# A new hand-over from attention to the depthwise convolution: idle TensorE products, a first shift in four pieces, and the last image's squares on other engines

**Profiler page.** How to read it: one execution, slowest core, us unless ns; L and a number is a source line. 1 busy time by engine, 2 the same in 40 slices (tenths; PEclk the granted TensorE clock), 3 DMA queues, 4 the chain that set the end, 5 groups by cost and what they waited for, 6 DMA issues and landing times.

```text
span 523.7 us, 10806 instructions
## 1 busy us (share of the span) xinstructions
PE 497.8 (95%) x3486; PEld 437.9 (84%) x3486; DVE 426.6 (81%) x1134; ACT 325.4 (62%) x841; POOL 204.7 (39%) x110
## 2 busy tenths in 40 slices
PE   2899899999999999999999997999999999999995
PEld 2578688787878887787888776989999999999995
DVE  4876977887787788778777548599999999999995
ACT  1457366556646655664665454477888888887860
POOL 3101552464265346426533545333341624334230
PEclk9999999999999999999999998699999999999998
DMA  7632022022102202220000000117253452725335
GB/s 248 162 104 81 1 82 80 2 81 82 48 33 80 80 3 77 80 69 12 1 1 1 1 15 22 35 21 218 72 153 110 110 152 69 216 71 153 111 111 151
DMA packets 52804, 41.88 MB, mean 80 GB/s; under 512 B 12146, under 2 KB 46526, under 8 KB 52766
## 3 DMA queue, kind: packets, MB, share of 16 engines
q1 hardware_dynamic: 52780, 41.57, 27.8%
HBM read 24.63 MB, written 17.05 MB: 80 GB/s over the span
## 4 chain that ended last, share of the span: by engine, by line
PE 85%; DVE 7%; issue 2%; DMA 2%; ACT 1%; SPq 1%; POOL 1%; DVEq 0%; POOLq 0%
PE bank L956 19%; PE bank L1061 11%; PE bank L1063 10%; PE bank L1062 9%; PE bank L939 9%; PE bank L1024 6%; PE bank L888 5%; PE bank L991 5%; PE bank L1001 3%; PE bank L1015 3%; PE bank L901 2%; PE bank L980 1%; PE bank L984 1%; DVE yT L862 1%; DVE band L690 1%
## 5 line engine op out<-in xcount | busy, mean ns | idle before, releaser
L505 ACT ACTIVATE band<-bank,edge 128x192 f32<-128x192 f32 x488 | 154.1, 531 | 40.3 <-PE bank L1063 31.4
L1061 PE MATMUL bank<-yT,band 128*128 (+1 forms) x512 | 106.6, 291 | 4.5 <-POOL yT L467 3.4
L467 POOL TENSOR_TENSOR yT<-yT,soft_room 128x2048 f32 (+3 forms) x18 | 67.5, 3751 | 109.9 <-DMA soft_room<-shift_rows 109.1
L1063 PE MATMUL bank<-yT,band 128*128 (+1 forms) x512 | 101.0, 280 | 0.0
L1062 PE MATMUL bank<-yT,band 128*128 (+1 forms) x512 | 97.7, 273 | 0.0
L423 POOL TENSOR_TENSOR band<-yT 128x2048 f32 (+1 forms) x14 | 50.4, 3600 | 116.4 <-ACT yT L518 116.4
L956 PE MATMUL bank<-nt_room,band 128*128 128x256 f32 x352 | 84.6, 380 | 0.5 <-ACT yT L518 0.5
L1061 PEld LDWEIGHTS bank<-yT,band 128*128 128x128 f32 x512 | 79.6, 196 | 6.5 <-issue 5.2
L1062 PEld LDWEIGHTS bank<-yT,band 128*128 128x128 f32 x512 | 79.9, 197 | 0.0
L1063 PEld LDWEIGHTS bank<-yT,band 128*128 128x128 f32 x512 | 79.8, 197 | 0.0
L862 DVE TENSOR_TENSOR yT<-yT,weights 128x512 f32 x64 | 74.8, 1170 | 0.0
(11 more groups left out here) (115 smaller groups left out, 727.1 us busy)
## 6 DMA issues: line engine op xcount, KB each, us to landing
out<-yT SPq DMA_DIRECT2D x15, 1024.0 KB, 5.8
yT<-in_x SPq DMA_DIRECT2D x10, 1024.0 KB, 5.5
band<-in_x SPq DMA_DIRECT2D x5, 1024.0 KB, 5.5
weights<-table_rows SPq DMA_DIRECT2D x16, 256.0 KB, 3.5
soft_room<-shift_rows SPq DMA_DIRECT2D x16, 128.0 KB, 6.2
band<-in_x SPq DMA_DIRECT2D x2, 512.0 KB, 4.5
out<-yT SPq DMA_DIRECT2D x2, 512.0 KB, 3.8
taps<-book_wide SPq DMA_DIRECT2D x12, 24.5 KB
```

The source lines that it names most:

```text
L467: return pool.tensor_tensor(own, own, shifts[:, u, chans, images].rearrange("p c b -> p b c").unsqueeze(3) .to_broadcast([P, images.stop - ...
L505: ins = nc.scalar.activation(dst, src, ACT.Copy, scale=keep)
L1061: T.matmul(dst[:, c, :, :], band[:, par, CB + ch, :], src, start=True, stop=False)
L1063: ins = T.matmul(dst[:, c, :, 0:HG - 1], band[:, par, ch, :], src[:, :, 1:HG], start=False, stop=True)
```

**Starting point.**

- time, median of 3 runs: 524.68 us (523.31 to 525.08)
- time of the profiled execution: 525.85 us
- its span in the trace: 523.7 us
- mean granted TensorE clock: 0.984
- TensorE (PE) busy: 497.8 us, 95%
- VectorE (DVE) busy: 426.6 us, 81%
- ScalarE (ACT) busy: 325.4 us, 62%
- GpSimd (POOL) busy: 204.7 us, 39%
- TensorE in the chain that ended last: 85%

**Reference program.**

```python
def _gn(v, G=32, eps=1e-05):
    g = v.reshape(B_, G, C_ // G, H_, W_)
    m = jnp.mean(g, axis=(2, 3, 4), keepdims=True)
    s = jnp.var(g, axis=(2, 3, 4), keepdims=True)
    return ((g - m) / jnp.sqrt(s + eps)).reshape(v.shape)

def _L0_conv_ref(embedx, W_qkv, b_qkv, W_proj, b_proj):
    p = jnp.einsum('oc,bchw->bohw', W_qkv, embedx) + b_qkv[None, :, None, None]
    ph = p.reshape(b, NUM_HS, DIM_1H, hw)          # q = k = v = ph
    att = jax.nn.softmax(jnp.einsum('bhdn,bhen->bhde', ph, ph) * hw ** (-0.5), axis=-1)
    out = jnp.einsum('bhde,bhen->bhdn', att, ph).reshape(b, c, h, w)
    return jnp.einsum('oc,bchw->bohw', W_proj, out) + b_proj[None, :, None, None]

def _L1_conv_ref(x, codebook, bias):
    weight = (codebook[_IDX] * _SIGNS)[:, None, :, :]     # 256 x 1 x 7 x 7
    out = lax.conv_general_dilated(x, weight, window_strides=(1, 1), padding=((3, 3), (3, 3)),
                                   feature_group_count=256)
    return out + bias[None, :, None, None]

x = x + _L0_conv_ref(_gn(x), ...)
x = x + _L1_conv_ref(_gn(x), ...)
```

**Change tried.**

- Behind the fills for block 1 and ahead of the first product of block 0, TensorE makes six products of `ones` with `ones` into a PSUM bank that block 0 then overwrites.
- The shift of block 0 is made for 15 images in four pieces of one quad (before: two pieces of two quads). The last image's shift still follows the first piece. TensorE waits for the piece of each quad, so `y_ready` counts four for block 0.
- Of the last image's squares, quarter 2 goes from VectorE to GpSimd, and quarter 3 from VectorE to ScalarE, which squares it directly from the PSUM bank. GpSimd's last-image shift no longer waits for VectorE; quad 2 of the convolution waits for ScalarE's square, as it uses that bank.
- GpSimd's shift of block 1 waits until the scales have been written (`r2_ready`); before, it followed the power directly.

```diff
--- before.py
+++ after.py
@@ -70,7 +70,8 @@
 QUARTERS = [(h, q) for h in range(CH) for q in range(2)]
 NEAR = 8
 FILLS = NEAR // 2
-WARM_UP = (11, 12)
+WARM_UP = (11, 12, 6)
+FIRST_PIECES = CB // QUAD
 FILL_AFTER = (1, 3, 5, 7)
 FIRST_FILL_AFTER = (4, 5, 6, 7)
 
@@ -380,7 +381,7 @@
             with sp.Fori(0, NBLK // 2 - 1) as it:
                 for u in range(2):
                     k = it * 2 + u
-                    sp.wait_ge(y_ready, k + 2)
+                    sp.wait_ge(y_ready, k + FIRST_PIECES)
                     load_shifts(k + 2, u)
                     sp.wait_ge(sum_ready, k * (CB // QUAD) + CB // QUAD)
                     load_tables(k + 2, u)
@@ -454,7 +455,7 @@
             pool.wait_ge(squared, B - 1)
             pool.tensor_tensor(sq[:, :, 0:HG // 2], sq[:, :, 0:HG // 2], sq[:, :, HG // 2:HG], ALU.add).then_inc(sq_ready, 1)
 
-            for j in range(2):
+            for j in range(3):
                 pool.wait_ge(x1_out, (B - 1) * 4 + j + 1)
                 own = yT[:, B - 1, :, 2 * j:2 * j + 2]
                 ins = pool.tensor_tensor(sq_last[:, :, 2 * j:2 * j + 2], own, own, ALU.mult)
@@ -468,13 +469,15 @@
                                           .to_broadcast([P, images.stop - images.start, chans.stop - chans.start, HG]), ALU.add)
 
 
-            shift(0, 0, slice(0, B - 1), slice(0, CB // 2))
+            quads = [slice(q * QUAD, (q + 1) * QUAD) for q in range(CB // QUAD)]
+            shift(0, 0, slice(0, B - 1), quads[0])
             pool.wait_ge(sq_ready, B)
             pool.wait_ge(x1_out, B * 4)
-            pool.wait_ge(last_squared, 2)
             shift(0, 0, slice(B - 1, B)).then_inc(y_ready, 1)
-            shift(0, 0, slice(0, B - 1), slice(CB // 2, CB)).then_inc(y_ready, 1)
+            for quad in quads[1:]:
+                shift(0, 0, slice(0, B - 1), quad).then_inc(y_ready, 1)
             power(B)
+            pool.wait_ge(r2_ready, 1)
             shift(0, 1).then_inc(y_ready, 1)
             with pool.Fori(1, NBLK // 2) as it:
                 for u in range(2):
@@ -525,6 +528,8 @@
                     band_copy(0, 0, 2)
                     for j in range(1, 4):
                         copy_out(j)
+                    nc.scalar.activation(sq_last[:, :, 6:8], X1[1][:, :].rearrange("p (k c) -> p c k", c=C), ACT.Square)\
+                        .then_inc(last_squared, 1)
                     return
 
                 def diagonal():
@@ -733,12 +738,8 @@
                 if only(i, B):
                     second_means()
                     band_some(0, 0, 1, 3)
-                    for j in (2, 3):
-                        dve.wait_ge(x1_out, (B - 1) * 4 + j + 1)
-                        own = yT[:, B - 1, :, 2 * j:2 * j + 2]
-                        V.tensor_tensor(sq_last[:, :, 2 * j:2 * j + 2], own, own, ALU.mult).then_inc(last_squared, 1)
                     sum_squares(B - 2, left=HG // 2)
-                    dve.wait_ge(last_squared, 2)
+                    dve.wait_ge(last_squared, 1)
                     sum_squares(B - 1, sq_last, left=HG)
                 def half_gram(h):
 
@@ -1039,9 +1040,9 @@
                 if pair == 0:
                     for f in range(FILLS):
                         pe.wait_ge(band_out[f], k + 1)
-                    pe.wait_ge(y_ready, 1 if only(k, 0) else k + 2)
-                if only(k, 0) and pair == CB // 4:
-                    pe.wait_ge(y_ready, 2)
+                    pe.wait_ge(y_ready, 1 if only(k, 0) else k + FIRST_PIECES)
+                if only(k, 0) and first and pair > 0:
+                    pe.wait_ge(y_ready, q + 1)
                 if only(k, 0) and pair == 2:
 
                     pe.wait_ge(sq_summed, B)
@@ -1050,7 +1051,7 @@
                                        ones[:, 0:1], start=True, stop=True)
                     ins.then_inc(total_done, 1)
                 if only(k, 0) and first:
-                    s, v = ((n_out, B), (x1_out, 4 * B), (x1_out, 4 * B), (var_ready, B + 1))[q]
+                    s, v = ((n_out, B), (x1_out, 4 * B), (last_squared, 1), (var_ready, B + 1))[q]
                     pe.wait_ge(s, v)
                 elif first:
                     pe.wait_ge(conv_out, (k - 1) * (CB // QUAD) + q + 1)
@@ -1072,6 +1073,9 @@
 
             for f in range(FILLS):
                 spread_fill(1, f)
+            pe.wait_ge(n_out, B)
+            for _ in range(WARM_UP[2]):
+                T.matmul(CONV[0][:, 0:P], ones[:, :], ones[:, :], start=True, stop=True)
             conv_block(0, 0, fill_after=FIRST_FILL_AFTER)
             with pe.Fori(0, NBLK // 2 - 2) as it:
                 for u in range(2):
```

**Estimate beforehand.** TensorE was taken to bound this stretch and nearly all that follows. Start 2.1, clock 6.5 and block 1's shift 0.4 sum to 9.0 us off 524.7, giving 515.7 us, range 514.0 to 519.5 us.

**Outcome.** Change in run time: -1.7%.

The changed kernel takes 515.71 us (median of 4 runs, 515.29 to 516.03) against 524.88 us before (4 runs, 523.31 to 525.53). The ratio is 0.9825, with a 95% interval of 0.9807 to 0.9843: 9.2 us less.

What follows compares the result with a forecast made beforehand.

Steps and rivals of the forecast that it cites:

- an earlier start: Turn from attention to convolution: shorter GpSimd first pass and no wait for VectorE's squares start the convolution about 2.1 us earlier.
- a clock that stays up: Block 0: idle products leave TensorE practically no gap, so 13.0 us of work at half rate take 6.5 us.
- moving GpSimd's shift of block 1 behind the scales: Block 1: VectorE's small copies are freed of a collision with GpSimd; one wait of about 1 us may go, counted 0.4.
- the collision: GpSimd's shift of block 1 collides with VectorE's small copies; moving the shift behind the scales frees them.
- the tables: With VectorE's copies freed they come in time for TensorE; a block 1 wait of about 1 us may go, counted 0.4.
- credited the products: Six idle products, about 0.24 us each, cover 319.8 to 321.2 ahead of block 0, so no clock fall is expected.
- A quad of 480 elements: GpSimd's first shift pass for block 0 should take about 1.2 us, against 2.37 us for 960 elements.

**Why the total was right and its parts were not.**

The change makes the kernel 9.2 us faster, 524.88 to 515.71 us, and 515.7 us were forecast, with 514.0 to 519.5 us as range. The sum was 2.1 us for an earlier start, 6.5 us for a clock that stays up, and 0.4 us for moving GpSimd's shift of block 1 behind the scales. Of the three only the first had the right size.

**The main cause is the step that was counted least: the order on GpSimd.** Put alone into the kernel before, the shift behind the scales wins 4.8 us (520.24 against 525.01 us, ratio 0.9857 to 0.9933); taken alone out of the changed kernel, it loses 5.1 us (520.77 against 515.71 us). The way is a chain off TensorE. The shift of block 1 lasts 4.08 us, and a VectorE copy of 32 columns beside it lasted 4.04 us instead of 0.18; behind the copy VectorE empties a PSUM bank into the bands of block 1, and TensorE needs that bank for a fill near the end of block 0. With the shift ahead of the scales TensorE waits 2.87 us there, in the changed kernel as well as in the kernel before with its gap filled by products, and in that wait the clock falls to 1.2 GHz. The Trainium skill, in "SBUF — State Buffer", section "Who interferes with whom", says that a VectorE copy and GpSimd can hold a port pair of SBUF against each other for a whole instruction, and that an instruction with at most one input in SBUF, outside the two-port modes, stays out of this. The traces agree with both: 4.04 against 0.18 us for the copy, and 2.68 us in both kernels for the eight `TENSOR_SCALAR` out of PSUM, though in the changed kernel they run right beside the shift.

Part of what the order is worth is clock as well: with the order alone undone, the execution without a sign of a fall was 3.8 us slower than the changed kernel, and the two with the most 5.7 us. The one trace of the kernel before does not have this wait, as TensorE was at half clock until 336.2 and came to the fill just behind the band. That its other executions wait there is inferred from the trace of the kernel before with six idle products, which has a short stretch at half clock, the wait of 2.88 us and a second fall.

**The prediction saw the collision and priced the wrong consumer.** It followed the copy to the tables, which were in time for TensorE but for about 1 us in block 1, and counted 0.4 us; that wait did go from 1.1 to 0.2 us. It did not follow the other user of VectorE's time, the band. The trace of before could have told it: the band ended at 338.56 and the fill that needs it started at 338.62. A chain that is done only 0.06 us ahead of its reader costs nothing yet, but it is the bound as soon as the reader is quicker.

**The clock was worth less than its half-rate stretch.** The half clock lasted 13.65 us in the trace of before, 322.6 to 336.2, and the 6.5 us that it cost the 13.0 us of work in it were counted in full. With the gap filled by fourteen idle products and nothing else changed, the clock stayed up through the gap and only 1.6 us were won (ratio 0.9964, 0.9947 to 0.9981), as the wait for the band took the rest. With the order in place as well, the products add another 1.3 us (520.24 to 518.98 us), which the runs do not tell from nothing (ratios 0.9857 to 0.9933 and 0.9863 to 0.9919); the traces have 3.4 us at half clock in the one and none in the other, which is worth 1.7 us. The length of that stretch is also no property of the kernel: after the same gap of 3.4 us it was 13.65 us in the profiled execution of before and 3.4 us in that with the order changed. Neither program had yet done anything different by then, and why the length varies I can't say. The profiled execution of before was one of the longer ones, at a mean clock of 0.984; three executions of it at 0.996 still took 522.1 us, and one with the order changed, also at 0.996, 517.5 us. At equal clock the order is thus worth 4.6 us, by that one execution. The Trainium skill, in "TensorE: Matmul & The Clock Gate", section "What's actually happening", knows two levels, 1.2 and 2.4 GHz; the traces agree, with 24 matmul instructions in 5 us at one and 48 at the other (one product of fp32 shows as two: fourteen as x28).

**In the changed kernel the early start keeps the clock, and not the idle products.** The forecast credited the products with it. Without them the changed kernel takes 515.43 us against 515.71 us, TensorE is idle for 1.10 us, and the granted clock stays at 1.00. GpSimd is ready that early, so they cover time in which the clock does not fall anyway. After a gap of 2.04 us, in the kernel before with six products, it did fall.

**The start was sized right.** 2.1 us were forecast and 2.2 us found: the pause from the last attention product to the convolution went from 3.40 to 1.20 us. A quad of 480 elements took 1.10 us on GpSimd where 1.2 was estimated, and the last image's piece needs no square of VectorE any more. The pieces of the shift and the squares were not tried apart; by the traces about 1.3 us are the smaller first piece (2.37 to 1.10 us) and 0.8 us the wait for VectorE that is gone. From the kernel before with order and products, 518.98 us, to the changed one, 515.71 us, it is 3.3 us, between separate sets of runs. In the traces TensorE's start differs by 2.5 us of them, 2.2 us in the pause and 0.3 us ahead of it; the rest stays open.

The steps, each put in after the other, are then 4.8 us for the order, 1.3 us for the clock and 3.3 us for the start, 9.4 us together against 9.2 us measured. The total of the forecast was right by luck, because two errors met: the clock, counted with 6.5 us, brought 1.3 to 1.6 us, and the order, counted with 0.4 us, brought 4.8 us.

**What to carry to other kernels.**

When one wait or a slow clock is taken away, look at every semaphore that TensorE passes in the stretch, and note when its sender was done: a sender that ends just ahead of the waiter, 0.06 us here, is the next bound, even if the table of waits shows nothing. A small VectorE copy in a chain that others wait for should not run beside a long GpSimd pass; let the long pass wait for it if its own result is needed late. Before you add idle products for the clock, run the kernel without them: the gap that is left may cost nothing.

**What the runs showed of the hardware.**

- Idle gaps of TensorE ahead of busy stretches, and the granted clock: after 1.10 us it stayed at 1.00. In a gap of 2.04 us it did not fall, but 0.9 us after TensorE had started again. In two waits of 2.87 us it fell 1.9 and 2.3 us after they began; behind one of 2.88 us it fell 0.8 us after its end. In two of 3.4 us it fell 2.8 and 3.2 us after they began. Three executions of the kernel before, at a mean clock of 0.996, can have had little of it in spite of that gap, as the traces without a fall have 0.997 to 0.998; none of them was traced.
- The half-rate stretches behind such gaps lasted 3.4 us (three times), 6.8 us (twice) and 13.65 us (once), with TensorE busy throughout all but their beginnings.
- A VectorE copy of 128x32 elements took 4.04 to 4.06 us beside a GpSimd shift of 4.06 to 4.08 us, and 0.18 us without one.
